# A four-layer graph network on one core: rows dealt to partitions in runs, and a reordered opening

**Trace summary.** How to read it: one execution, slowest core, us unless ns; L and a number is a source line. 1 busy time by engine, 2 the same in 40 slices (tenths; PEclk the granted TensorE clock), 3 DMA queues, 4 the chain that set the end, 5 groups by cost and what they waited for, 6 DMA issues and landing times.

```text
span 286.0 us, 3919 instructions
## 1 busy us (share of the span) xinstructions
PE 267.2 (93%) x1565; PEld 144.8 (51%) x1565; DVE 128.9 (45%) x228; ACT 86.7 (30%) x158; POOL 102.2 (36%) x89
## 2 busy tenths in 40 slices
PE   6898499999999999999999999999999999999980
PEld 5764364554737466366365444443574653544340
DVE  1353765648311011136776577768410110356562
ACT  3354173533421303044254233222220110221320
POOL 0000772397630000012742634599800000128642
PEclk9999599999999999999999999999999999999997
DMA  7979948120107060400001101100000000000033
GB/s 215 344 245 366 334 157 289 42 106 2 37 1 219 4 186 2 144 2 0 0 2 37 37 2 38 37 0 2 0 2 1 0 2 0 0 2 0 0 73 74
DMA packets 27569, 21.47 MB, mean 75 GB/s; under 512 B 18336, under 2 KB 20384, under 8 KB 27552
## 3 DMA queue, kind: packets, MB, share of 16 engines
q1 hardware_dynamic: 26496, 20.98, 24.1%
q10 hardware_dynamic: 1056, 0.26, 0.4%
HBM read 19.14 MB, written 2.10 MB: 74 GB/s over the span
## 4 chain that ended last, share of the span: by engine, by line
PE 80%; SPq 6%; DMA 3%; DVE 3%; ACT 3%; issue 2%; POOL 1%; POOLq 1%
PE pt L366 54%; PE folded L379 15%; PE turned L337 5%; DMA centred<-in_x_dram 3%; PE turned L373 3%; SPq L274 2%; POOL rstd L692 1%; PE folded L373 1%; SPq L268 1%; ACT at L461 1%; PE turned L391 1%; PE folded L337 1%; ACT pt_sb L469 1%; POOLq L79 1%; SPq L295 1%
## 5 line engine op out<-in xcount | busy, mean ns | idle before, releaser
L692 POOL TENSOR_TENSOR rstd<-var_eps,minus_half 128x8 f32<-128x8 f32 x32 | 52.1, 1641 | 173.5 <-DVE var_eps L585 173.5
L366 PE MATMUL pt<-at,z 128*64 128x512 f32 x384 | 85.4, 595 | 0.0
L469 ACT ACTIVATE pt_sb<-pt 128x512 f32<-128x512 f32 x48 | 28.7, 597 | 127.8 <-PE pt L366 127.7
L366 PE MATMUL pt<-at,xf 128*64 128x512 f32 x256 | 57.6, 596 | 0.0
L366 PEld LDWEIGHTS pt<-at,z 128*64 128x64 f32 x384 | 26.5, 137 | 49.6 <-issue 48.5
L603 DVE TENSOR_TENSOR z<-turned,inv_sum 128x512 f32<-128x512 f32 x16 | 11.1, 692 | 72.5 <-PE turned L373 72.5
L593 DVE TENSOR_TENSOR xf<-y,rstd 128x512 f32<-128x512 f32 x32 | 28.0, 876 | 29.9 <-POOL rstd L692 29.9
L366 PEld LDWEIGHTS pt<-at,xf 128*64 128x64 f32 x256 | 17.8, 137 | 32.5 <-issue 32.0
L366 PE MATMUL pt<-at,centred 128*64 128x512 f32 x128 | 29.7, 606 | 0.8 <-ACT at L461 0.8
L461 ACT ACTIVATE at<-turned 128x512 f32<-128x512 f32 x44 | 25.4, 595 | 16.6 <-PE turned L337 16.6
L479 ACT ACTIVATE square<-y 128x512 f32<-128x512 f32 x32 | 20.2, 631 | 33.0 <-DVE y L561 17.8
(11 more groups left out here) (63 smaller groups left out, 174.2 us busy)
## 6 DMA issues: line engine op xcount, KB each, us to landing
a_rows<-in_adj_dram SPq DMA_DIRECT2D x14, 1024.0 KB, 7.6
a_rows<-in_adj_dram SPq DMA_DIRECT2D x4, 512.0 KB, 6.5
out_dram<-xf SPq DMA_DIRECT2D x16, 128.0 KB, 2.1
centred<-in_x_dram SPq DMA_DIRECT2D x14, 128.0 KB, 4.6
centred<-in_x_dram ACTq DMA_DIRECT2D x2, 128.0 KB, 5.5
w_sb<-in_L_gnn_weight_dram SPq DMA_DIRECT2D x2, 64.0 KB, 5.6
b_sb<-in_L_gnn_bias_dram SPq DMA_DIRECT2D x2, 32.0 KB, 5.2
w_rows<-in_L_gnn_W_dram SPq DMA_DIRECT2D x2, 16.0 KB, 7.4
```

Of the source, the lines that this page charges most:

```text
L366: last = nc.tensor.matmul(pt[n % 2][g * feat:(g + 1) * feat, :], source[:, 2 * c + g, :], at[q % AT_SLOTS][:, g, c, :], start=(c == 0), st ...
L469: nc.scalar.activation(pt_sb[n % 2][:, :], pt[n % 2][:, :], ACT.Copy).then_inc(pt_copied, 1)
L692: nc.gpsimd.tensor_tensor(cols_of(rstd, q), cols_of(var_eps, q), minus_half[:, :], ALU.pow)\
```

**Timings so far.**

| what | before |
|---|---|
| median of 3 runs (lowest to highest), us | 289.51 (288.46 to 289.73) |
| the profiled execution, us | 287.78 |
| its span, us | 286.0 |
| TensorE matmul (PE) busy | 267.2 us, 93% |
| TensorE weight load (PEld) busy | 144.8 us, 51% |
| VectorE (DVE) busy | 128.9 us, 45% |
| ScalarE (ACT) busy | 86.7 us, 30% |
| GpSimd (POOL) busy | 102.2 us, 36% |
| PE busy in 20 to 30 us, in 30 to 40 us | 6.85 us, 7.80 us |
| granted clock of TensorE in the same | 0.98, 0.68 |

**Computes.**

```python
deg = clip(sum(adj, 2), 1)
x = layernorm(x + (adj / deg) @ x)
x = layernorm(x + (adj @ x) @ W1.T)
d = sum(adj, -1) ** -0.5;  L = eye - d[:, :, None] * adj * d[:, None, :]
T0, T1 = eye, L;  T2 = 2 L @ T1 - T0;  T3 = 2 L @ T2 - T1
x = layernorm(x + sum_k (T_k @ x) @ W2[k] + b2)
x = layernorm(x + adj @ (x @ W3) + b3)
```

**Change tried.** Partition p holds nodes 4p to 4p+3 of a graph in place of nodes p, 128+p, 256+p, 384+p, so x and output move in pieces of 1 KB and adjacency in pieces of 8 KB; one transfer carries both graphs of a pair of x or output. A transpose therefore takes every fourth column of a row. SBUF tiles of x hold one graph after the other, PSUM banks still alternate, and the operations that read both use four-dimensional views. The first two graphs are loaded in halves of rows instead of halves of columns. The x pairs 1 to 3 are issued ahead of the adjacency that follows, GpSimd issues the weights, and the opening's order changes on TensorE, VectorE and ScalarE.

```diff
-    a_view = adj.rearrange("b (t p) m -> b p t m", p=P)
-    x_view = x.rearrange("b (t p) f -> b p t f", p=P)
-    out_view = out.rearrange("b (t p) f -> b p t f", p=P)
+    a_view = adj.rearrange("b (p t) m -> b p t m", p=P)
+    x_view = x.rearrange("(q g) (p t) f -> q p g (t f)", g=2, p=P)
+    out_view = out.rearrange("(q g) (p t) f -> q p g (t f)", g=2, p=P)
...
-                for g in range(2):
-                    sp.dma_start(centred[q % SLOTS][:, g:rows:2, :], x_view[2 * q + g])\
-                        .then_inc(x_loaded[q % SLOTS], 16)
+                sp.dma_start(runs_of(centred[q % SLOTS]), x_view[q]).then_inc(x_loaded[q % SLOTS], 16)
...
-                for g in range(2):
-                    sp.dma_start(out_view[2 * q + g], xf[q % SLOTS][:, g:rows:2, :]).then_inc(stored[q % SLOTS], 16)
...
+                sp.dma_start(out_view[q], runs_of(xf[q % SLOTS])).then_inc(stored[q % SLOTS], 16)
...
+            half = tiles // 2
             for b in range(2):
-                sp.dma_start(a_rows[b][:, :, 0:half], a_view[b, :, :, 0:half]).then_inc(a_first_half[b], 16)
-                sp.dma_start(a_rows[b][:, :, half:nodes], a_view[b, :, :, half:nodes]).then_inc(a_loaded[b], 16)
+                sp.dma_start(a_rows[b][:, 0:half, :], a_view[b, :, 0:half, :]).then_inc(a_first_half[b], 16)
+                sp.dma_start(a_rows[b][:, half:tiles, :], a_view[b, :, half:tiles, :]).then_inc(a_loaded[b], 16)
+            load_x(1)
             load_a(2)
-            load_x(1)
+            load_x(2)
             load_a(3)
-            load_weights()
-            load_a(4)
-            load_a(5)
-            load_x(2)
-            load_a(6)
-            load_a(7)
             load_x(3)
+            for b in range(4, 8):
+                load_a(b)
...
                 for t in range(tiles):
                     last = nc.tensor.transpose(bank_of(use)[:, t * P:(t + 1) * P],
-                                               a_rows[b % A_BUFS][:, t, c * P:(c + 1) * P], ident[:, :])
+                                               a_rows[b % A_BUFS][:, t, c:nodes:tiles], ident[:, :])
                 last.then_inc(turned_done, 1)
+
+            def turn_half(b, half):
+
+                pe.wait_ge((a_first_half, a_loaded)[half][b], 16)
+                for c in range(tiles):
+                    use = ("job", b * tiles + c)
+                    if half == 0 and held_before(use) is not None:
+                        wait_taken(pe, held_before(use))
+                    for t in range(half * tiles // 2, (half + 1) * tiles // 2):
+                        last = nc.tensor.transpose(bank_of(use)[:, t * P:(t + 1) * P],
+                                                   a_rows[b][:, t, c:nodes:tiles], ident[:, :])
+                    if half == 1:
+                        last.then_inc(turned_done, 1)
...
             keep_busy(14)
-            for job in range(0, 4):
-                turn(job)
-            keep_busy(14)
-            for job in range(4, 8):
-                turn(job)
+            turn_half(0, 0)
+            turn_half(0, 1)
+            keep_busy(10)
+            turn_half(1, 0)
+            turn_half(1, 1)
             product(MEAN, 0)
+            pe.wait_ge(weights_loaded, 16 * 8)
+            nc.tensor.transpose(pt[1][:, 0:feat], w1_rows[:, :], ident[0:feat, 0:feat]).then_inc(w1_turned, 1)
             for job in range(8, 16):
                 turn(job)
             fold(MEAN, 0)
-            pe.wait_ge(weights_loaded, 16 * 8)
-            nc.tensor.transpose(pt[0][:, 0:feat], w1_rows[:, :], ident[0:feat, 0:feat]).then_inc(w1_turned, 1)
+            pe.wait_ge(w1_copied, 1)
             product(MEAN, 1)
             for job in range(16, 24):
                 turn(job)
             fold(MEAN, 1)
-            pe.wait_ge(w1_copied, 1)
             product(MEAN, 2)
...
             sum_feat(1)
             centre(1)
-            for job in (10, 13):
-                take_turned(job)
+            take_turned(10)
+            take_turned(13)
+            set_up_weights()
             add_mean(0)
             sum_feat(2)
             centre(2)
+            take_turned(18)
+            take_turned(21)
             sum_squares(MEAN, 0)
-            set_up_weights()
-            take_turned(18)
+            add_mean(1)
             normalise(MEAN, 0)
-            take_turned(21)
-            add_mean(1)
             sum_feat(3)
             centre(3)
-            sum_squares(MEAN, 1)
             take_turned(26)
             take_turned(29)
+            sum_squares(MEAN, 1)
+            add_mean(2)
             normalise(MEAN, 1)
-            add_mean(2)
...
+            def load_weights():
+                pool.dma_start(w1_rows[:, 0:feat], w1).then_inc(weights_loaded, 16)
...
+            load_weights()
+
```

More of the change, by code:

```diff
@@ L255, in by_row, with by_graph, graphs_of, bank_graphs @@
             return cols_of(t, q).unsqueeze(2).broadcast_to([P, rows, width])
-        def as_rows(b):
-            return b[:, :].rearrange("p (r f) -> p r f", f=feat)
+        def by_graph(t, q, width=feat):
+            return cols_of(t, q).rearrange("p (g t) -> p g t", g=2).unsqueeze(3).broadcast_to([P, 2, tiles, width])
+        def graphs_of(t):
+            return t[:, :, :].rearrange("p (g t) f -> p g t f", g=2)
+        def bank_graphs(b):
+            return b[:, :].rearrange("p (t g f) -> p g t f", g=2, f=feat)
+        def runs_of(t):
+            return t[:, :, :].rearrange("p (g t) f -> p g (t f)", g=2)
         block = ctx.enter_context(nc.Block())
@@ L317, in _ @@
             for k in range(SLOTS):
-                sp.wait_ge(stored[k], 16 * 2 * pairs // SLOTS)
+                sp.wait_ge(stored[k], 16 * pairs // SLOTS)
         @block.tensor
@@ L329, in turn @@
                 use = ("job", job)
-                if b < 2:
-                    pe.wait_ge(a_first_half[b] if c < tiles // 2 else a_loaded[b], 16)
-                elif c == 0:
+                if c == 0:
                     pe.wait_ge(a_loaded[b % A_BUFS], 16 * (b // A_BUFS) + 16)
@@ L365, in product @@
                     for g in range(2):
-                        last = nc.tensor.matmul(pt[n % 2][g * feat:(g + 1) * feat, :], source[:, 2 * c + g, :],
+                        last = nc.tensor.matmul(pt[n % 2][g * feat:(g + 1) * feat, :], source[:, g * tiles + c, :],
                                                 at[q % AT_SLOTS][:, g, c, :],
@@ L480, in square_y @@
                                      scale=feat ** -0.5).then_inc(squared, 1)
-            for g in range(2):
-                act.dma_start(centred[0][:, g:rows:2, :], x_view[g]).then_inc(x_loaded[0], 16)
+            act.dma_start(runs_of(centred[0]), x_view[0]).then_inc(x_loaded[0], 16)
             def place_weights():
@@ L496, in _ @@
             for q in range(4):
-                for job in range(q * rows, (q + 1) * rows):
-                    if not by_dve(job):
-                        take_turned(job)
-                if q > 0:
-                    square_y(MEAN, q - 1)
+                own = [job for job in range(q * rows, (q + 1) * rows) if not by_dve(job)]
+                for job in own[:3]:
+                    take_turned(job)
+                if q >= 2:
+                    square_y(MEAN, q - 2)
+                for job in own[3:]:
+                    take_turned(job)
                 if q == 2:
@@ L505, in _ @@
                     copy_pt(MEAN, q)
+            square_y(MEAN, 2)
             for section, jobs in zip(SECTIONS, JOBS):
@@ L524, in sum_feat @@
             def sum_feat(q):
-                dve.wait_ge(x_loaded[q % SLOTS], 32 * (q // SLOTS) + 32)
+                dve.wait_ge(x_loaded[q % SLOTS], 16 * (q // SLOTS) + 16)
                 nc.vector.tensor_reduce(cols_of(feat_sum, q), centred[q % SLOTS][:, :, :], AX.X, ALU.add)\
@@ L546, in add_mean @@
                 dve.wait_ge(fold_done, product_count(MEAN, q))
-                sums = folded[k][:, feat - 1:nodes:feat]
-                nc.vector.tensor_scalar(cols_of(clipped, q), sums, 1.0, None, ALU.max).then_inc(clip_done, 1)
-                nc.vector.tensor_copy(cols_of(rowsum, q), sums).then_inc(rows_summed, 1)
+                sums = folded[k][:, :].rearrange("p (t g f) -> p g t f", g=2, f=feat)[:, :, :, feat - 1]
+                nc.vector.tensor_scalar(cols_of(clipped, q).rearrange("p (g t) -> p g t", g=2), sums, 1.0, None,
+                                        ALU.max).then_inc(clip_done, 1)
+                nc.vector.tensor_copy(cols_of(rowsum, q).rearrange("p (g t) -> p g t", g=2), sums)\
+                    .then_inc(rows_summed, 1)
                 dve.wait_ge(clip_done, q + 1)
@@ L555, in add_mean @@
                 mine = others(y[q % 2])
-                nc.vector.tensor_tensor(mine, others(as_rows(folded[k])), by_row(inv_deg, q, feat - 1), ALU.mult)\
-                    .then_inc(part_done, 1)
+                nc.vector.tensor_tensor(graphs_of(y[q % 2])[:, :, :, 0:feat - 1],
```

(38 more changed lines are left out.)

**Estimate beforehand.** TensorE, busy 93% of the span, was taken to bound the kernel; 289.5 - 6.2 (opening) - 0.4 (last store) + 1.4 (waits for weights) gave 284.3 us, between 279.5 and 292.0.

**Outcome.** The edit cost 1.8% of the run time.

The changed kernel takes 294.85 us (median of 4 runs, 292.45 to 296.42), the kernel before 289.62 (4 runs, 288.46 to 290.33): a ratio of 1.0175, 95% interval 1.0107 to 1.0243. It is slower, by about 5.2 us.

A forecast was written before the change was run, and what follows sets the result against it.

The forecast's parts named there:

- The opening's wait and low clock: At the opening: TensorE's 4.64 us wait for VectorE's copy of job 18, then about 1.6 us low clock; most won.
- Sets up the weights earlier: At the opening: with x loaded ahead in larger pieces, claimed to win most of 6.2 us.
- The weights from another queue: Behind the first product, near 16 us: two TensorE waits for the weights, about 1.4 us lost, an estimate.
- The strided weight load: Adjacency transposes: loads taking every fourth column, if twice as long and unhidden, add about 29 us, to about 313 us.
- the rival: Strided weight load in all 256 transposes: about 29 us added; one chance in four of a loss at some size.
- The last store: At the end: one store issue in place of two, which took 0.92 us together, saves some 0.4 us.

**Why the prediction was wrong.**

The main cause of the slowdown is the order of GpSimd's work. The opening no longer holds TensorE back for VectorE's copy, so it runs into the next wait, which the kernel before had hidden: GpSimd weighs the layer weights behind the first pair's roots, ScalarE stands 8.24 us in front of its copies of these weights, and behind them in its program stand the copies that free TensorE's PSUM banks. TensorE then idles 5.44 us and runs slowly for the next sixteen transposes (1.95 and 1.68 us for eight, against 1.12). With the weighing put first in GpSimd's program and nothing else touched, the kernel took 286.59 us in place of 294.85, and was faster than the kernel before.

**The opening's wait and low clock, counted as 6.2 us won: the step that failed.** The prediction held that x loaded ahead and an earlier weights' set-up would remove VectorE's late copy of job 18 (4.64 us) and the low clock behind it (1.6 us), and that the kernel would keep this. The first half was right: from the first to the third product the opening is 5.26 us shorter. The second was wrong. "Sets up the weights earlier" was read from VectorE alone, where it is true (24.88 us against 31.29). The weights go on to GpSimd and then ScalarE, and there nothing became earlier: GpSimd's program has them behind its first root, which needs a variance that came at 31.65 us in place of 28.85, and its last operation on the weights moved from 37.57 to 40.45. The trace of before showed GpSimd at that work from 33.24 on and ScalarE at the copies at 38.14, with no wait, because TensorE was late by itself. Taking TensorE's wait away makes that next one visible. Between the third and the fourth product the kernel lost 6.30 us, more than it had won. That GpSimd came 2.9 us later is not what made the wait: with the weights loaded and turned as in the kernel before, and nothing else put back, GpSimd was through at 37.03, earlier than before, and TensorE still waited 5.28 us; that kernel took 291.51 us, and 284.85 with GpSimd's weighing put first as well.

**The weights from another queue, counted as 1.4 us: a term with the wrong mechanism.** The prediction feared that TensorE would wait for the weights. It did not: their transpose ran at 19.06 us without a wait. Instead GpSimd's queue delayed the second graph's adjacency, so that TensorE waited 1.85 us for its last half and the first product started 3.15 us later. With the weights issued by ScalarE's queue TensorE did not wait for the graph, but the weights came late, and it waited for them 2.20 us; the kernel took 295.69 us. Only with the weights loaded and turned as in the kernel before were both waits gone. With GpSimd's weighing put first as well that gave 284.85 us, and the weights' queue is then worth about 1.5 us, 2.7 without that edit; that this lies near the 1.4 us is luck. The Trainium skill, page "DMA: Bandwidth & Descriptors", section "SWDGE vs HWDGE vs iDMA", says that each DMA engine takes turns between its queues. The late second graph agrees with that, but no run here shows single engines, and ScalarE's queue did not hold the graph back with the same weights: why GpSimd's does stays open.

**The strided weight load, named as the way to 313 us: real, but small.** Reading every fourth column lengthened eight transposes from 1.04 to 1.12 us, not to twice that. A kernel in which GpSimd weighs first and ScalarE's queue issues the weights took 288.94 us, and 285.88 with the columns read side by side: the stride of all 256 transposes costs 3.06 us, about 12 ns each. The prediction's sum had nothing for it and gave no price for a small one, and the rival had 29 us; neither was right. The weight loads do lengthen, from 142 to 209 ns each, but the transposes by far less, so most of it is hidden. The Trainium skill, page "SBUF — State Buffer", section "Door 1: The DMA port swizzle", speaks of a penalty for accesses on different 16-byte lines. The trace agrees that there is one, and puts it at 8% of a transpose here.

**The last store, counted as 0.4 us: right.** From the end of the last normalisation to the end of the span the kernel took 3.1 us before and 2.6 after.

The forecast was 10.5 us too low. The runs put 6.7 to 8.3 us on GpSimd's order (291.51 against 284.85, and 294.85 against 286.59) and 3.06 on the stride; with the weights a little above their 1.4 us that is about the whole, by an estimate that takes these losses as separate. The 284.85 us that the kernel took with GpSimd weighing first and the weights loaded and turned as before are near the 284.3 that was forecast for the change as it stood, but that is luck and no credit to the forecast: it left out 3 us for the stride, and it missed the two waits.

**What to carry to other kernels.**

When a change removes the wait that ended last, follow every engine to the next wait in its program before counting the gain, above all engines that work in order on several chains: here the weighing of the weights, wanted soon, stood behind a root in GpSimd's program, in the kernel before too, where a late TensorE hid it. "Done earlier" must hold for the last engine of the chain, not the first. A small load on a new queue has to be judged by which transfer it delays, not only by when it lands itself.

**What the runs showed of the hardware.**

A weight load that takes one float32 in four lengthened by half (142 to 209 ns) while the transposes behind it lengthened by only 8%. The groups of loads before and after (busy us in all, mean ns of one; then the idle time before them):

```profile
L337 PEld LDWEIGHTS turned<-ident,a_rows 128*128 128x128 f32 x192 | 21.5, 142 | 12.8 <-issue 11.7 <-DMA a_rows<-in_adj_dram 1.0
```

```profile
L331 PEld LDWEIGHTS turned<-ident,a_rows 128*128 128x128 f32 x176 | 24.4, 209 | 16.2 <-issue 16.1
```

TensorE's clock was low behind each of its waits of 2.20 to 5.44 us in these openings (granted 0.68 to 0.84 in the stretch of 10 us around it). In the kernel in which GpSimd weighs first and ScalarE's queue issues the weights, after the wait of 2.79 us for the weights, eight transposes took 1.98, 1.91 and 1.91 us before they came back towards 1.12. The granted clock there was 0.72 in 20 to 30 us, part of it at the lower of its two levels (1.2 in place of 2.4 GHz), and the fold behind the four groups starts at 26.13, 6.51 us after their start, where the next four took 3.95 (30.79 to 34.74): the low clock cost 2.56 us, about as much as the wait had lasted:

```profile
19.32 0.37 PE L436 MATMUL pt<-ident,w_rows 64*128 64x64 f32 x1 [2.79 <-DMA b_sb<-in_L_gnn_bias_dram]
...
19.62 1.98 PE L331 MATMUL turned<-ident,a_rows 128*128 128x128 f32 x8
...
21.39 1.91 PE L331 MATMUL folded<-ident,a_rows 128*128 128x128 f32 x8
```

Larger pieces cut the packets from 27,569 to 7,217, and no row shows time won by that for adjacency: in the kernel before TensorE had waited for it 0.7 us at the longest.
